# Post-norm layer on 8 cores: activation pages shared between groups, quantization spread over down units, and down partial sums routed through a scratch

**Profile.** One profiled execution on the slowest core, in us unless ns is written; L12 is line 12 of the kernel. 1 busy time (PEld: TensorE's weight loads), 2 busy tenths in 40 slices (PEclk: granted clock), 3 DMA queues, 4 the chain that ended last, 5 costly groups with the idle time before them and its releaser, 6 DMA issues.

```text
span 1791.7 us, 26995 instructions; the slowest of 8 cores (1764.9 to 1791.7 us)
## 1 busy us (share of the span) xinstructions
PE 1531.1 (85%) x8909; PEld 906.8 (51%) x9004; DVE 1579.4 (88%) x2009; ACT 1349.7 (75%) x1110; POOL 50.5 (3%) x52
## 2 busy tenths in 40 slices
PE   3678668999989888898989988898998887978995
PEld 1444343444434434587634443787444344767884
DVE  3747898999999999967899999877999999988994
ACT  4714747999978888756898888767988887465764
POOL 0000000000000000001000000011000000110000
PEclk8688789999999999998999999999999999998997
DMA  9910362444433333588844333699533335899525
GB/s 299 313 54 4 78 154 94 141 141 143 160 121 136 126 134 125 153 173 181 198 142 141 132 127 129 170 207 202 164 140 123 123 132 157 194 227 234 178 94 188
DMA packets 61674, 274.78 MB, mean 153 GB/s; under 512 B 5984, under 2 KB 23136, under 8 KB 35424
## 3 DMA queue, kind: packets, MB, share of 16 engines
q1 hardware_dynamic: 54624, 247.88, 43.8%
q0 software_dynamic: 6912, 25.17, 9.3%
HBM read 231.08 MB, written 41.94 MB: 152 GB/s over the span
## 4 chain that ended last, share of the span: by engine, by line
issue 32%; DVE 26%; PE 17%; DMA 11%; ACT 10%; SPq 1%; DVEq 1%; ACTq 0%; another core or an unknown queue 0%; POOLq 0%
DMA WST<-wdA 7%; DVE WQ L888 6%; PE bank L575 6%; ACT ABS L591 4%; PE bank L550 4%; PE bank L552 3%; DVE ABS L825 3%; ACT WST L594 3%; DVE Y L867 3%; DVE INTER L962 2%; DMA WST<-wuA 2%; DVE ABS L830 2%; DVE IQ L957 2%; ACT Y L601 1%; DMA INTER<-xprev 1%
## 5 line engine op out<-in xcount | busy, mean ns | idle before, releaser
L550 PE MATMUL bank<-XQ,WQ 128*128 128x512 bf16 x1943 | 738.9, 380 | 68.5 <-DVE WQ L888 65.5
L552 PE MATMUL bank<-XQ,WQ 128*128 128x512 bf16 x1944 | 738.9, 380 | 6.5 <-DVE WQ L888 4.1
L594 ACT ACTIVATE WST<-WST 128x2048 bf16<-128x2048 uint16 x192 | 468.7, 2487 | 0.0
L867 DVE SCALAR_TENSOR_TENSOR Y<-WST,WINV 128x2048 f16<-128x2048 f32 x192 | 438.0, 2284 | 1.6
L591 ACT ACTIVATE ABS<-WST 128x2048 bf16<-128x2048 bf16 x192 | 358.7, 1905 | 68.6 <-DMA WST<-wdA 35.2
L575 PE MATMUL bank<-WQ,IQ 128*128 128x256 bf16 x3072 | 356.4, 279 | 21.4 <-DVE WQ L888 20.6
L550 PEld LDWEIGHTS bank<-XQ,WQ 128*128 128x128 bf16 x1984 | 194.4, 98 | 318.9 <-issue 93.0
L575 PEld LDWEIGHTS bank<-WQ,IQ 128*128 128x128 bf16 x3072 | 306.4, 100 | 67.6 <-issue 25.1
L552 PEld LDWEIGHTS bank<-XQ,WQ 128*128 128x128 bf16 x1984 | 194.3, 98 | 228.7 <-issue 2.8
L888 DVE TENSOR_TENSOR WQ<-Y,WEM 128x4096 bf16<-128x4096 f16 x96 | 219.6, 2287 | 3.6 <-DVE Y L880 2.0
L825 DVE TENSOR_TENSOR ABS<-ABS 128x2048 bf16<-128x2048 bf16 x96 | 116.9, 1218 | 68.8 <-ACT ABS L591 68.7
(11 more groups left out here) (145 smaller groups left out, 1218.8 us busy)
## 6 DMA issues: line engine op xcount, KB each, us to landing
WST<-wgA SPq DMA_DIRECT2D x64, 1024.0 KB, 6.1
WST<-wuA SPq DMA_DIRECT2D x64, 1024.0 KB, 6.2
WST<-wdA SPq DMA_DIRECT2D x64, 1024.0 KB, 6.2
resd<-YB POOLq DMA_DIRECT2D x24, 512.0 KB, 11.6
resd<-IM POOLq DMA_DIRECT2D x24, 512.0 KB, 11.3
INTER<-xprev SPq DMA_DIRECT2D x16, 512.0 KB, 13.4
INTER<-xown SPq DMA_DIRECT2D x16, 512.0 KB, 13.7
resd<-IQ SPq DMA_DIRECT2D x32, 256.0 KB, 5.2
```

The lines of the kernel that those rows point to most:

```text
L550: h.matmul(psG(n, hf)[:], wq[:, c * 128:(c + 1) * 128], xs, start=(c == 0), stop=(c == NC - 1))
L552: mm = h.matmul(psU(n, hf)[:], wq[:, 2048 + c * 128:2048 + (c + 1) * 128], xs, start=(c == 0), stop=(c == NC - 1))
L594: h.activation(lobf(wtile(v, i)), lo16(wtile(v, i)), Act.Copy, scale=STICKY).then_inc(w_stk, 1)
L867: h.scalar_tensor_tensor(Y16[:, i * 2048:(i + 1) * 2048].rearrange("p (c m) -> p c m", m=128), wtile(v, i).rearrange("p (c m) -> p c m", m ...
```

**Old kernel.**

| what | value |
|---|---|
| median time | 1791.68 us |
| profiled execution | span 1791.7 us on core 6, the slowest; the eight spans go from 1764.9 to 1791.7 us |
| busy, share of the span | DVE (VectorE) 88%, PE (TensorE) 85%, ACT (ScalarE) 75%, POOL (GpSimd) 3% |
| weight and other loads, queue q1 | 247.88 MB, 43.8% of 16 engines' span |
| GpSimd's adding DMAs, queue q0 | 25.17 MB, 9.3% of 16 engines' span |
| quantizing one slot, mean of each instruction | 1216 ns (L942) + 683 ns (L952) + 682 ns (L957), all on DVE |

**Task.**

```python
x = hidden_states                                  # (4, 2048, 2048) f32
x = layernorm(x + attention(x, w_q, w_k, w_v, w_o, gate, M, z))
# q_act, q_w: blocks of 32 along the last axis share one exponent,
# each element is rounded to a tiny float with 3 (q_act) or 1 (q_w) mantissa bits
g = q_act(x) @ q_w(w_gate).T                       # 2048 -> 8192
u = q_act(x) @ q_w(w_up).T                         # 2048 -> 8192
inter = silu(g) * u
y = q_act(inter) @ q_w(w_down).T                   # 8192 -> 2048
out = layernorm(x + y)
```

**Patch.** INTER and IQ become one buffer of 48 pages of 2 KB per partition. Half of a group's slots are quantized in place of older data, so that a group's slots need not all be quantized during the next group's gu units: group 1's slots 0 to 7 now go one to each unit of dn0, 8 to 15 to every second unit of gu2; group 2's likewise to dn1 and gu3. Groups 0 and 3 stay as they were. The results of dn0 and dn1 are written plainly to scratch tensors in DRAM from three buffers, and a DMA from DRAM to DRAM adds them into resd in 32 parts of 256 KB, paced by gu2's and gu3's matmuls. The result of dn2 is copied into SBUF, and resd is added into it there by 8 DMAs of 1 MB. The running maximum gets a second input buffer, and GpSimd's DMA scratch size is set to 4096.

```diff
 def part_buffer(e):
-    return (e // 2) % 2
+    return (e // 2) % 3
...
     kind, g, t = UNITS[u]
-    if kind == "gu" and g > 0:
-        return [(g - 1) * NC + t]
+    if kind == "gu" and g == 1:
+        return [t]
+    if kind == "gu" and g > 1 and t % 2 == 0:
+        return [(g - 1) * NC + NC // 2 + t // 2]
+    if kind == "dn" and g < NG - 2:
+        return [(g + 1) * NC + t]
     if kind == "dn" and g == NG - 2:
         return [(NG - 1) * NC + 2 * t, (NG - 1) * NC + 2 * t + 1]
...
-    nc = bass.Bass("TRN2", target_bir_lowering=False)
+    nc = bass.Bass("TRN2", target_bir_lowering=False, dynamic_dma_scratch_size=4096)
...
-        INTER = sb("INTER", [128, NC * T])
-        IQ = sb("IQ", [128, NC * T], BF16)
+        PAGES = sb("PAGES", [128, 3 * NC * HT])
+        INTER = PAGES[:, 0:2 * NC * HT]
+        IQ = PAGES[:, 2 * NC * HT:3 * NC * HT].bitcast(BF16)
...
+        places = lambda g, t: (2 * t, 2 * t + 1) if g % 2 == 0 else (2 * t + 1, 2 * NC + t)
+        qslot = lambda g, t: page(2 * t if g % 2 == 0 else 2 * NC + t).bitcast(BF16)
...
-                        h.wait_ge(iq_y, (NG - 1) * NC + 2 * j + 2)
-                        for k in (e, e + 2):
-                            h.wait_ge(d_acc[part_buffer(k)], 16 * (part_uses(k, part_buffer(k)) + 1))
-                        h.dma_start(out=yt[:, j], in_=resd[j].rearrange("p k i m -> p k (i m)")).then_inc(d_rl[j], 16)
...
                 def silu(n, hf):
                     h.wait_ge(gu_mm, 2 * n + hf + 1)
-                    if n >= NC:
+                    if n >= NC and hf == (n // NC + 1) % 2:
                         h.wait_ge(iq_y, n - NC + 1)
+                    elif n >= 2 * NC:
+                        h.wait_ge(dn_mm, 2 * NC * (n // NC - 1))
...
                 def down_copy(e):
                     h.wait_ge(dn_mm, e + 1)
-                    b, g = part_buffer(e), e // (2 * NC)
+                    b = part_buffer(e)
+                    if e >= KEPT:
+                        j, q = (e - KEPT) // 4, e % 4
+                        if j < 4:
+                            h.wait_ge(gu_mm, 2 * NC * NG)
+                        else:
+                            h.wait_ge(iq_y, (NG - 1) * NC + 4 * j - 12)
+                        h.activation(yt(j)[:, q].rearrange("p r m -> p (r m)"), psD(e)[:], Act.Copy,
+                                     scale=Y_SCALE).then_inc(dn_cp, 1)
+                        return
                     if part_uses(e, b) > 0:
                         h.wait_ge(d_acc[b], 16 * part_uses(e, b))
-                    if b == 1:
-                        h.wait_ge(i_run, (g + 2) * (NC - 1))
-                        h.wait_ge(i_inv, g + 2)
                     h.activation(ypart(e), psD(e)[:], Act.Copy, scale=Y_SCALE).then_inc(dn_cp, 1)
...
-                for e in range(0, LAST, 2):
-                    j, b = (e // 4) % (NC // 2), (e // 2) % 2
-                    if e >= 2 * NC and j == 0 and b == 0:
-                        for i in range(2):
-                            h.wait_ge(d_acc[i], 16 * part_uses(e, i))
-                    h.wait_ge(dn_cp, e + 2)
-                    h.dma_start(out=resd[j][:, 4 * b:4 * b + 4].rearrange("p k i m -> p (k i m)"), in_=ypair(e),
-                                accum_op=Alu.add).then_inc(d_acc[b], 16)
+                for g in range(NG - 2):
+                    for e in range(2 * NC * g, 2 * NC * (g + 1), 2):
+                        j, b = (e // 4) % (NC // 2), (e // 2) % 2
+                        h.wait_ge(dn_cp, e + 2)
+                        h.dma_start(out=scrd[g][j][:, 4 * b:4 * b + 4].rearrange("p k i m -> p (k i m)"),
+                                    in_=ypair(e)).then_inc(d_acc[part_buffer(e)], 16)
...
+                    for n in range(2 * NC):
+                        j, p, b = n // 4, 64 * (n % 4 // 2), n % 2
+                        h.wait_ge(gu_mm, 2 * NC * (g + 2) + n)
+                        h.dma_start(out=resd[j, p:p + 64, 4 * b:4 * b + 4].rearrange("p k i m -> p (k i m)"),
+                                    in_=scrd[g][j, p:p + 64, 4 * b:4 * b + 4].rearrange("p k i m -> p (k i m)"),
+                                    accum_op=Alu.add).then_inc(d_add[g], 16)
+                h.wait_ge(d_add[NG - 3], 16 * 2 * NC)
+                for j in range(NC // 2):
+                    h.wait_ge(dn_cp, KEPT + 4 * j + 4)
+                    h.dma_start(out=yt(j).rearrange("p q r m -> p q (r m)"),
+                                in_=resd[j].rearrange("p (q r) i m -> p q (r i m)", r=2), accum_op=Alu.add).then_inc(d_rl[j], 16)
```

More of the change, by code:

```diff
@@ L82 @@
 LAST = (NG - 1) * NC * 2
+KEPT = (NG - 2) * NC * 2
 DN_ALL = NG * NC * 2
 def part_buffer(e):
-    return (e // 2) % 2
+    return (e // 2) % 3
 def part_uses(e, b):
-    return sum(1 for k in range(0, e - e % 2, 2) if part_buffer(k) == b)
+    return sum(1 for k in range(0, min(e - e % 2, KEPT), 2) if part_buffer(k) == b)
 def slots_to_quantize(u):
@@ L105, in slots_to_quantize, with maxima_end @@
     return []
+def maxima_end(w):
+    return UNITS[w][1] if gu_index(w) is not None and UNITS[w][2] == NC - 1 else None
 def build_program():
-    nc = bass.Bass("TRN2", target_bir_lowering=False)
+    nc = bass.Bass("TRN2", target_bir_lowering=False, dynamic_dma_scratch_size=4096)
     xown = nc.dram_tensor("xown", [NC, 128, T], F32, kind="ExternalInput").ap()
@@ L129, in build_program @@
     resd = nc.dram_tensor("resd", [NC // 2, 128, 8, 2, 128], F32, kind="Internal").ap()
+    scrd = [nc.dram_tensor(f"scr{i}", [NC // 2, 128, 8, 2, 128], F32, kind="Internal").ap() for i in range(NG - 2)]
     with ExitStack() as st:
@@ L142, in build_program @@
         YB = sb("YB", [128, 2 * HT])
+        PB = sb("PB", [128, 4 * HT])
+        IABS2 = sb("IABS2", [128, T], BF16)
         IM = sb("IM", [128, 4 * T], BF16)
@@ L159, in build_program @@
         islot = lambda t: INTER[:, t * T:(t + 1) * T]
+        page = lambda n: PAGES[:, n * HT:(n + 1) * HT]
+        places = lambda g, t: (2 * t, 2 * t + 1) if g % 2 == 0 else (2 * t + 1, 2 * NC + t)
+        gslot = lambda g, t: PAGES[:].rearrange("p (n m) -> p n m", m=HT)[:, places(g, t)[0]:places(g, t)[1] + 1:
+                                                                         places(g, t)[1] - places(g, t)[0]]
+        ghalf = lambda g, t, hf: page(places(g, t)[hf])
+        qslot = lambda g, t: page(2 * t if g % 2 == 0 else 2 * NC + t).bitcast(BF16)
+        halves = lambda ap: ap.rearrange("p (i m) -> p i m", m=HT)
         ihalf = lambda t, hf: INTER[:, t * T + hf * HT:t * T + (hf + 1) * HT]
@@ L170, in build_program @@
         pair3 = lambda ap: ap.rearrange("p (i c m) -> p i c m", i=2, m=128)
-        part = [YB[:], IM[:, 0:2 * T].bitcast(F32)]
+        part = [YB[:], PB[:, 0:2 * HT], PB[:, 2 * HT:4 * HT]]
         ypair = lambda e: part[part_buffer(e)]
@@ L212, in build_program @@
         turned = [words(a, 512) for a in (0, 512, 1024, 1536, 6656, 7168)]
-        yt = INTER[:].rearrange("p (j k m) -> p j k m", k=8, m=256)
+        ytx = XQ[:].bitcast(F32).rearrange("p (j q r m) -> p j q r m", q=4, r=2, m=256)
+        ytc = INTER.rearrange("p (j q i r m) -> p j q i r m", q=4, i=2, r=2, m=256)[:, :, :, 1]
+        yt = lambda j: ytx[:, j] if j < 4 else ytc[:, j - 4]
+        ytk = lambda j, k: yt(j)[:, k // 2, k % 2, :]
+        yt4 = lambda i, k: (ytx, ytc)[i][:, :, k // 2, k % 2, :]
         sums = YB[:, 512:640]
@@ L222, in build_program @@
         off = YB[:, 704:712]
-        yres = [words(2048 * k, 2048) for k in range(4)] + [WST[k // 2][:, (k % 2) * 2048:(k % 2 + 1) * 2048] for k in range(4)]
+        yres = [ABS[:].bitcast(F32), Y16[:].bitcast(F32), WQ[0][:, 0:4096].bitcast(F32), PB[:]] + [WST[k // 2][:, (k % 2) * 2048:(k % 2 + 1) * 2048] for k in range(4)]
         d_const = sem("d_const")
@@ L231, in build_program @@
         d_w = [[sem(f"d_w{s}{i}") for i in range(2)] for s in range(2)]
-        d_acc = [sem(f"d_acc{i}") for i in range(2)]
+        d_acc = [sem(f"d_acc{i}") for i in range(3)]
+        d_add = [sem(f"d_add{i}") for i in range(NG - 2)]
         d_rl = [sem(f"d_rl{j}") for j in range(NC // 2)]
@@ L349, in _ @@
                         load(v, i)
-                    if UNITS[v - 4][0] == "dn" and UNITS[v - 4][1] == NG - 2:
-                        j = UNITS[v - 4][2]
-                        e = (NG - 2) * NC * 2 + 4 * j
-                        h.wait_ge(iq_y, (NG - 1) * NC + 2 * j + 2)
-                        for k in (e, e + 2):
-                            h.wait_ge(d_acc[part_buffer(k)], 16 * (part_uses(k, part_buffer(k)) + 1))
-                        h.dma_start(out=yt[:, j], in_=resd[j].rearrange("p k i m -> p k (i m)")).then_inc(d_rl[j], 16)
                 for n in range(16):
@@ L541, in _ @@
                     wq = WQ[v % 2]
-                    after_group = kind is not None and v > 0 and UNITS[v - 1][0] == "gu" and UNITS[v - 1][2] == NC - 1
+                    ended = maxima_end(v - 1)
                     h.wait_ge(w_q, v + 1)
```

(81 more changed lines are left out.)

**After the run.** The edit saved 1.2% of the run time.

The changed kernel takes 1769.01 us (median of 5 runs) beside 1790.45 us for the kernel before on the same chip: a ratio of 0.9875, 95% interval 0.9852 to 0.9897, so about 22 us less, where 65 were forecast. Medians are over all runs; ratios leave out runs in which the cores of a die showed a lower clock and took some per cent longer. The profiled execution's slowest core, core 6 again, has a span of 1764.6 us (before 1791.7).

The account below looks back on a forecast made before the run. It took VectorE to bound gu1 to gu3 and the DMA to bound dn0; gains of 41 us (gu units), 18 (dn0), 6 (dn1) and 2 (dn2) sum to 67 us, predicting 1725 us, range 1702 to 1762.

Parts of the forecast that it names:

- 41 of the forecast 67 us: gu0 to gu3: all 32 units set the end, each 1.3 us shorter, 41 us of the 67 us summed gain.
- 18 and 6 us: dn0 and dn1: adding DMAs become plain writes, VectorE or TensorE sets the pace; 8 x 2.2 and 8 x 0.7 us.
- The 2 us counted for dn2: dn2: VectorE keeps two slots a unit; loading the sum no longer competes with adding stores, 2 us gained.
- A pair of units then needs 31.4 - 2.6 = 28.8 us of VectorE, 14.4 each: gu2 and gu3: 2.6 us of slot work leaves every second unit, so units average 14.4 us instead of 15.7.
- the way to the other side: gu2 and gu3: moved additions delay weight loads, 17.2 us a unit, 48 us lost against 26 gained, 1814 us; slower 0.04.

**Why the prediction was right in the down groups and wrong in the sum.**

The main cause of the measured outcome: the change made the down groups shorter, and gu2 and gu3, from which 41 of the forecast 67 us were to come, stayed nearly as long as they were, because slots in only every second unit cost them 17 us and the additions moved into them 11. As means over the eight cores (a stage runs from its first quantized weight tile to that of the next), dn0, dn1 and dn2 together fell from 396.1 to 380.4 us, and gu2 and gu3 together only from 500.3 to 496.8. With half a slot in every unit and no additions the same two groups took 468.3 us, and the kernel 0.9722 of the time before in place of 0.9875.

**The down groups: right in mechanism.** The prediction read dn0 and dn1 as limited by the DMA, expected 15.0 us a unit once the additions leave them, and counted 18 and 6 us for that. On the mean of the cores they came to 15.1 and 15.0 us a unit. On core 6, from whose trace it was read, they lost 15 and 7 us (137.9 to 122.6 and 125.9 to 119.3), with VectorE busy in 117.67 of 123 us afterwards, as forecast. With the additions alone put back into them, dn0 and dn1 took 252.0 us on the mean of the cores in place of 241.0, as long as before the change (251.3). But core 6 was the slowest core before: the mean gain over the cores is 7 and 3 us. The 2 us counted for dn2 were too few: it lost 9 us on core 6 (148 to 139) and 5 in the mean; its part now stays in SBUF, the DMA share fell from 0.87 to 0.62, and VectorE is busy in 136.90 of 139 us. That the stores were what held it is likely, but no run put them back.

**gu2 and gu3: the step that failed** is "A pair of units then needs 31.4 - 2.6 = 28.8 us of VectorE, 14.4 each", and its use as the length of all 32 units, 41 us less in all. Three things were wrong with it, each measured.

First, the size of a slot. The mean times of its three instructions add up to 2.58 us, but VectorE's busy time in gu2 fell only from 246.44 to 229.93 us for 8 slots taken out (measured without the additions): 2.06 us each, 33 us for 16 slots, not 41. Successive instructions overlap: one of 1.22 us that starts at 1379.48 ends at 1380.70, and the next starts at 1380.61. The Trainium skill, Perfetto Trace Analysis, section Optimizing Scalar/DVE Operations, puts the data-access overhead of a VectorE instruction on SBUF at about 60 ns of engine time and says that its profiled latency is about twice that, since the write acknowledgement overlaps with the next instruction. The overlap of these rows, 90 ns, agrees with it in kind. And 2.06 us is the right price only where the engine never waits: with half a slot in every unit and no additions, 32.0 of these 33 us arrived.

Second, the averaging over a pair. A unit without a slot takes 13.67 us of VectorE, about as long as TensorE's matmuls of that unit (14.0 us), and VectorE then needs a result that TensorE and ScalarE give only at the end of that unit. So the unit without a slot banks nothing, and the one with a slot begins with a wait of 0.81 us and takes 16.51 us: 30.2 us for the pair, not 28.8 (the times are of one core in gu3, with the additions left out). With the additions left out, the step from a whole slot in every second unit to half a slot in each, with the same busy time of VectorE, took gu2 and gu3 from 485.7 to 468.3 us. The uneven spreading costs 17 us, the largest of the three. Some 5 of these came by way of TensorE's clock. At the end of a unit with a slot TensorE waits 2.2 us for its tile, and after some of these waits part of the next unit ran at the lower clock; VectorE's wait was then 2.49 us in place of 0.81, and the unit with a slot took 18.2 us in place of 16.5. That happened three times in gu2 and gu3 on seven cores and four times on the eighth, and never with half a slot in every unit and no additions.

Third, the additions. The prediction had named their delay of the weight loads as the way to the other side, at 17.2 us a unit and 1814 us. The mechanism was there and the size was not: the second weight tile landed 8.8 us after its issue in place of 5.2, and with the additions left out gu2 and gu3 took 11 us less (485.7 in place of 496.8), that is 0.35 us a unit and not 1.5. The Trainium skill, DMA: Bandwidth & Descriptors, section Issuing engines are not separate DMA queues, says that DMAs issued from different engines end up on the same 16 DMA engines and interleave; the later landing of SyncE's loads while GpSimd's additions run, 8.8 us in place of 5.2, agrees with it.

So 41 us forecast are 8 that were never in the slots, 17 lost by alternating, 11 lost to the additions, 1 that did not arrive even with half slots and no additions, and the 3.5 us measured (the figures are rounded).

**The two halves of the change take from each other.** With the slots left one in each gu unit, dn0 to gu3 (the four stages dn0, gu2, dn1, gu3) sum to 739.9 us; with the additions left in dn0 and dn1, to 739.0; with both moved, as in the change, to 737.8; before, to 751.6. Either move alone gives about what both give. A slot put into dn0 or dn1 costs nothing while the DMA limits them (252.0 us with the slots, 251.3 without) and 6.5 us once it does not; the additions cost gu2 and gu3 5 us while VectorE is full (505.4 against 500.3) and 10 to 12 where it has slack to lose (496.8 against 487.0 with the additions in dn0 and dn1, 479.9 against 468.3 with half slots).

**What to carry to other kernels.**

Work moved off a full engine pays back in full, in a pipeline whose steps hand over like these, only if every step gets the same share. Of 33 us taken from VectorE, 32.0 arrived with the rest spread evenly, and 14.6 (500.3 to 485.7 us) with it in every second unit, the additions left out both times. So spread it as finely as the pipeline steps: lead gained in a light step is lost at the next handover. Price what leaves an engine by the difference in its busy time over a stretch, not by the sum of its instructions' mean times. And when two changes act on neighbouring stages, each limited by something else, price them together: what one relieves, the other may fill.

**What the runs showed of the hardware.**

A DMA that adds into DRAM took about twice as long to land as a plain one of the same size, both beside the weight loads: 512 KB from SBUF landed in the scratch in 4.8 and 5.2 us (medians, one for each kind of result buffer) in the changed kernel, and in the residual in 9.3 and 8.5 us with the additions put back into dn0 and dn1 alone; before the change it was 11.3 and 11.6 us. DMA issues of the changed kernel, from its page:

```profile
resd<-scr POOLq DMA_DIRECT2D x64, 256.0 KB, 6.8
scr<-PB POOLq DMA_DIRECT2D x21, 512.0 KB, 4.8
```

Alternating units also reached TensorE's clock. Without the additions and with a slot in every second unit, the engine idled for 2.1 to 2.2 us before every second unit, and after some of these waits, not all, a stretch was granted less than the full 2.4 GHz. Windows of all engines of that kernel on core 4 in gu3:

```profile
1302.00:1316.00 14.00, 13.95 (x58) 6.01 (x57) 13.36 (x16) 12.87 (x8) 0.00 (x0) 0.88 0.44 151
1316.00:1334.00 18.00, 15.72 (x74) 7.11 (x74) 15.72 (x19) 15.55 (x11) 0.00 (x0) 1.00 0.35 117
1334.00:1348.00 14.00, 13.95 (x66) 6.25 (x65) 13.23 (x15) 12.98 (x9) 0.00 (x0) 1.00 0.45 152
```

And VectorE's wait for ScalarE behind the first of them:

```profile
1318.17 0.69 DVE L978 TENSOR_TENSOR PAGES<-PAGES,bank 128x512 f32<-128x512 f32 x1 [2.49 <-ACT PAGES L630]
```

In the first, a mean of 0.88 means that part of the stretch ran at the lower level, 1.2 GHz: 58 matmuls fit in where the next such unit, in the third line, has 66. The unit behind it took 18.2 us in place of 16.5, since VectorE waited 2.49 us at its head in place of 0.81. In gu2 and gu3 three units of a core (four on core 1) were longer by about 1.7 us in this way, some 5 of the 17 us that alternating cost. With half a slot in every unit and no additions, where a gate matmul waited at most 0.9 us for its tile, the granted clock was 1.00 throughout gu2 and gu3.
